# Writing out the rare rows and columns of a deformable tap, with loops only behind them

### What is the reference?

```python
off = conv(catmap, w_off) + b_off          # two offsets for each of nine taps
py = ys + ki - 1.0 + dy;  px = xs + kj - 1.0 + dx
vals = _bilinear_gather(catmap, py, px)    # bilinear, zero outside the map
conv = einsum('bckhw,ock->bohw', vals, w_def) + b_def
w = sigmoid(batch_norm(conv));  return x * w
```

### What was edited?

Rows seven to nine of the first four columns are written out as nested Ifs, with the loop only behind them. The first block beyond four columns is written out, its six first rows too; a loop over rows and one over blocks follow under Ifs of their own. The tests inside are the same as before.

```diff
                         def far_row(y, x0):
+                            dve.drain()
                             clamp(e[0], 0, held(y, RB - H, top) - 1)
...
+                        def far_columns(x0):
+                            dve.drain()
+                            for m in range(WX):
+                                clamp(part[:, m, :], 1, held(x0, RB - W, top) + (m - 1))
+                            clamp(hats[:, bass.ds(odd, 1), WX, :], 1, held(x0, RB - W, top) + (WX - 1))
+                            dve.drain()
+                            v.scalar_tensor_tensor(hat(0, WX - 1), ...)
+                            v.scalar_tensor_tensor(hat(WX - 1), ...)
+                            dve.drain()
+                            far_rows(0, x0, WY)
...
+                        def far_rows(q, x0, stop):
+                            with dve.If(ylo + q <= yhi):
+                                if q < stop:
+                                    far_row(ylo + q, x0)
+                                    far_rows(q + 1, x0, stop)
+                                else:
+                                    with dve.Fori(stop, REACH) as n:
+                                        with dve.If(ylo + n <= yhi):
+                                            far_row(ylo + n, x0)
...
-                        with dve.If(ylo + WY <= yhi):
-                            dve.drain()
-                            with dve.Fori(WY, REACH) as q:
-                                with dve.If(ylo + q <= yhi):
-                                    far_row(ylo + q, xlo)
+                        far_rows(WY, xlo, WY + 3)
                         with dve.If(xlo + WX <= xhi):
-                            dve.drain()
-                            with dve.Fori(1, NBX) as bx:
-                                x0 = xlo + WX * bx
-                                with dve.If(x0 <= xhi):
...
-                                    with dve.Fori(0, REACH) as q:
-                                        with dve.If(ylo + q <= yhi):
-                                            far_row(ylo + q, x0)
+                            far_columns(xlo + WX)
+                            with dve.If(xlo + 2 * WX <= xhi):
+                                with dve.Fori(2, NBX) as bx:
+                                    with dve.If(xlo + WX * bx <= xhi):
+                                        far_columns(xlo + WX * bx)
                         dve.drain().then_inc(s_tap, 1)
```

More of the change, by code:

```diff
@@ L1883, in far_row @@
                             dve.drain()
+                        def far_columns(x0):
[4 more added lines that the diff above has]
+                            dve.drain()
+                            v.scalar_tensor_tensor(hat(0, WX - 1), part[:, 0:WX - 1, :], 1.0, part[:, 1:WX, :],
+                                                   ALU.add, ALU.subtract)
+                            v.scalar_tensor_tensor(hat(WX - 1), part[:, WX - 1, :], 1.0, hat(WX), ALU.add, ALU.subtract)
+                            dve.drain()
+                            far_rows(0, x0, WY)
                         for columns, chosen in ((WX, xlo + (WX - 1) <= xhi), (WX - 1, xhi <= xlo + (WX - 2))):
@@ L1887, in _ @@
                                 rows_of(0, columns)
-                        dve.wait_ge(s_hat, NHAT * k + NHAT)
-                        with dve.If(ylo + WY <= yhi):
-                            dve.drain()
-                            with dve.Fori(WY, REACH) as q:
-                                with dve.If(ylo + q <= yhi):
-                                    far_row(ylo + q, xlo)
-                        with dve.If(xlo + WX <= xhi):
-                            dve.drain()
-                            with dve.Fori(1, NBX) as bx:
-                                x0 = xlo + WX * bx
-                                with dve.If(x0 <= xhi):
[L1900 to L1908, removed]
-                                    with dve.Fori(0, REACH) as q:
-                                        with dve.If(ylo + q <= yhi):
-                                            far_row(ylo + q, x0)
```

### What does the profiler show before the change?

One profiled execution on the slowest core, in us unless ns is written; L12 is line 12 of the kernel. 1 busy time (PEld: TensorE's weight loads), 2 busy tenths in 40 slices (PEclk: granted clock), 3 DMA queues, 4 the chain that ended last, 5 costly groups with the idle time before them and its releaser, 6 DMA issues. The chain is left out here.

```text
span 4581.2 us, 80559 instructions
## 1 busy us (share of the span) xinstructions
PE 3673.3 (80%) x31993; PEld 1530.3 (33%) x31993; DVE 3305.6 (72%) x4227; ACT 1333.8 (29%) x2243; POOL 1655.3 (36%) x1023
## 2 busy tenths in 40 slices
PE   4989898989898989999999999999999764253113
PEld 2434343333333333333333333333333221121000
DVE  3959595959595969696868686878686713988644
ACT  1323232222222222323232223232323213254128
POOL 2626261616161626252525353534342104132000
PEclk9999999999999999999999999999999865677555
DMA  2020202020202020202020202121212144000119
GB/s 52 23 52 22 52 21 53 21 52 21 52 22 52 23 52 22 54 20 54 20 54 20 54 21 54 26 50 27 43 18 41 27 91 122 7 21 14 42 44 374
DMA packets 102741, 216.51 MB, mean 47 GB/s; under 512 B 46488, under 2 KB 83864, under 8 KB 94712
## 3 DMA queue, kind: packets, MB, share of 16 engines
q1 hardware_dynamic: 88600, 172.04, 14.3%
q10 hardware_dynamic: 13728, 38.97, 5.5%
HBM read 72.61 MB, written 60.87 MB: 29 GB/s over the span
## 5 line engine op out<-in xcount | busy, mean ns | idle before, releaser
L1046 DVE TENSOR_TENSOR prods<-pb,windows 128x896 f32<-128x896 f32 x1792 | 1834.7, 1082 | 124.7 <-PE pb L1281 115.6
L1303 PE MATMUL po<-prods,w 64*64 64x448 f32 x14784 | 1749.5, 543 | 12.1 <-ACT taken L776 7.4
L1281 PE MATMUL pb<-parts,sel_p 64*64 64x448 bf16 x7168 | 794.3, 370 | 59.4 <-DVE prods L1046 55.9
L1303 PEld LDWEIGHTS po<-prods,w 64*64 64x64 f32 x14784 | 643.3, 134 | 334.6 <-issue 143.8
L640 POOL TENSOR_SCALAR x_bin<-x_in,bin_s,bin_t 64x784 bf16<-64x784 f32 x240 | 715.9, 2983 | 46.6 <-issue 46.6
L1281 PEld LDWEIGHTS pb<-parts,sel_p 64*64 64x64 bf16 x7168 | 233.8, 106 | 877.9 <-DVE prods L1046 711.8
L776 ACT ACTIVATE taken<-po 64x448 f32<-64x448 f32 x224 | 120.7, 539 | 1065.8 <-PE po L1303 1064.5
L1376 PE MATMUL po<-prods,wdyn 128*64 128x448 f32 x1792 | 353.8, 545 | 13.5 <-DVE x_cur L991 6.9
L649 POOL TENSOR_TENSOR rest<-hat 64x448 f32<-64x448 f32 x112 | 127.4, 1138 | 530.7 <-ACT hat L735 530.7
L1223 PE MATMUL po<-x_bin,w 128*64 128x448 bf16 x2880 | 308.6, 374 | 0.0
L619 POOL TENSOR_TENSOR rstd<-var_eps,neg_half 128x1 f32<-128x1 f32 (+1 forms) x49 | 29.3, 599 | 763.7 <-DVE var_eps L907 761.1
(11 more groups left out here) (178 smaller groups left out, 4114.3 us busy)
## 6 DMA issues: line engine op xcount, KB each, us to landing
x_in<-in_x SPq DMA_DIRECT2D x112, 224.0 KB, 2.8
x_scratch<-x_cur SPq DMA_DIRECT2D x16, 1568.0 KB, 5.1
out<-y SPq DMA_DIRECT2D x16, 1568.0 KB, 18.4
front<-x_scratch SPq DMA_DIRECT2D x12, 1568.0 KB, 13.7
prods<-windows ACTq DMA_DIRECT2D x128, 97.5 KB, 6.2
prods<-windows SPq DMA_DIRECT2D x128, 97.5 KB, 6.7
im<-map_scratch SPq DMA_DIRECT2D x72, 101.4 KB
parts<-high SPq DMA_DIRECT2D x448, 14.0 KB, 1.8
```

What stands on the lines that cost most here:

```text
L1046: v.tensor_tensor(duo_slots(c, t).rearrange("p h (r c) -> p h r c", c=W), pb2[(i * BC + c * NDUO + t) % 2][:, :, 0:CH] .rearrange("p h (r ...
L1281: last = mm(bank(i, n, place(t, half))[s * C:(s + 1) * C, :], sel_p[rows_of, 8 * s + t % 8, :], parts[number % 2][rows_of, t // 8, :], sta ...
L1303: last = mm(po[s != half][half * C:(half + 1) * C, 0:CH], w1[rows_of, k, :], at_q, start=q == half, stop=q == NGROUPS - 1)
```

### What were the times without the change?

| | |
|---|---|
| median of three runs | 4578.16 us (4573.12 to 4582.35) |
| profiled execution, its own time | 4582.93 us |
| its span | 4581.2 us |
| VectorE busy, whole span | 3305.6 us (72%) |
| TensorE busy, whole span | 3673.3 us (80%) |
| first and last start of the copy on L1915, one for each tap | 3940.1 and 4429.9 us |
| granted TensorE clock, 4277 to 4320 us | 0.50 |

### What did the forecast say?

The prediction took VectorE to set the end of the sampling stage, with one long hole of 75.81 us. Its sum was 4578 - 75 + 2, about 4505 us, range 4495 to 4518.

### Faster or slower?

The kernel now needs 0.75% less time.

The changed kernel takes 4545.39 us (median of five runs, 4532.42 to 4545.88) against 4578.16 us before; the ratio is 0.9925, with a 95% interval of 0.9908 to 0.9942. That is 33 us or 0.7% faster, where 73 us were forecast, and outside the forecast range. The profiled execution took 4545.88 us, its span is 4544.0 us.

A forecast was written before the change was run, and what follows sets the result against it.

The forecast's parts named there:

- The empty passes fill the hole: VectorE, sampling stage, before the L1915 copy: 110 empty row and 27 block passes fill 75.81 us; 75 us go.
- Nothing that runs beside the hole takes its place: Sampling stage: TensorE has finished its chunks, ScalarE is released by the same signal, the gate stage only starts earlier.
- Some time comes back between the far rows: Between the three far rows on VectorE, where the loop's end is missing: some 0.4 us comes back, twice.
- If longer jumps cost 0.3 us more, nine taps add 3 us.: Every tap jumps over eighteen far-row copies instead of two; at 0.3 us more each, nine taps add 3 us.
- the sum: The forecast's total for the kernel: 4578 - 75 + 2, about 4505 us.
- The 0.35 us per tap: Idle before L1915 in the eight other taps of the old kernel, 2.8 us together, false tests and jumps included.
- The strongest way to end slower: Jumps or tap loop's way back stall for instruction fetching, over 8.4 us in nine taps: 4585 us; slower: 0.02.

### Why was the prediction half right and its time wrong?

The main cause of the outcome is two effects of opposite sign. The empty passes of two loops, 75.8 us of doing nothing, are gone; with the old loops cut to the one block and three rows that these inputs need, and no code added, the kernel took 4502.0 us, 77 us less than before. But the written-out rows made VectorE's tap loop grow from 311 to 659 instructions, and its code has to be fetched again in every tap: queue 14, which carries instructions, moved 56 packets in the sampling stage where it moved 5 before. That gives 43 us back, the distance from 4502.0 to the measured 4545.4.

**The empty passes fill the hole, 0.54 and 0.61 us each, and lie on the path.** Right. The hole of 75.8 us became 3.2 us, and cutting the passes alone brought 77 us.

**Nothing that runs beside the hole takes its place.** Right. With the loops cut, the stage's end and the kernel's moved by the whole amount.

**Some time comes back between the far rows, where the loop's end is missing.** Right, and small: the idle time before the clamps that open these rows went from 2.0 to 1.1 us.

**"If longer jumps cost 0.3 us more, nine taps add 3 us."** This is the step that failed. The jump over the far code costs 3 us in every tap: from its test at 4392.1 to the drain behind it at 4395.1 us, where 0.2 us lay before. Over nine copies that is 31.5 us of idle time instead of the 3.4 us with the loops cut. The way back of the tap loop, which the sum left out, costs 2.8 us more in eight taps: idle before the range reductions, which open each tap, went from 28.9 to 51.0 us. The entry to the far block costs 2.5 us, once. The 0.35 us per tap read from the kernel before was true, but for a loop whose code was all held, that is, kept on the chip from one round to the next, and it could not be carried over to one of twice the length.

**The strongest way to end slower was named as a stall for the fetching of instructions, of which no row showed a sign.** The mechanism was real. It needed 8.4 us per tap to cancel the gain, and the jump and the way back together cost about 6 us. Ending slower had a chance of 2%, and the sum held nothing for such a stall: all the added code stood in it with 2 us, and was worth 43. That it is the fetching, and not the changed tests, is shown by dead code: 346 instructions that never run, put in the old loop, made it 40 us slower (ratio 1.0093) and raised the instruction packets of queue 14 from 154 to 205, the very number of the changed kernel. The same code behind the loop cost one stall of 3.0 us and moved the time by nothing clear of its interval (1.0008, 0.9997 to 1.0020).

Length alone does not decide; the place counts too. With only 46 dead instructions inside, the old kernel lost 36 us. With the loop untouched and moved by 55 instructions it lost 48 us, of which about 24 are a separate effect: its 137 empty passes took 0.18 us more each. The loop before the change ended at VectorE's instruction 11464 and paid no stall; loops ending at 11513 and 11519 paid 21.9 and 21.6 us on the way back, and the second of them has the same 311 instructions. The Trainium skill states in "Runtime: NRT & Kernel Launch", section Instruction fetch mechanics, that most engines hold two blocks of 256 instructions and that "A taken branch whose target isn't in the current 2-page window forces a DMA fetch of the target page before execution can continue". By that rule a loop of 311 or 360 instructions fits or not by where it lies, and one of 659 fits nowhere; the traces agree in all these cases. The two further packets of 8 KB on queue 14 for the one stall behind the loop, both between 4431 and 4436 us, also agree with its block of 16 KiB. Where the edges of the blocks lie, and the window's size itself, was not measured here.

**The range calculation gives some of it back.** The prediction had no such term. L1793, an operation on four partitions, takes 0.15 us when GpSimd is idle and up to 3 us when it is clamping the next offsets. Before the change, in VectorE's timeline:

```profile
4159.33 2.92 DVE L1793 TENSOR_TENSOR lim<-lim,whole 4x1 f32<-4x1 f32 x1
```

with GpSimd in the same tap at

```profile
4158.16 5.47 POOL L1650 TENSOR_SCALAR raw<-raw 128x1568 f32<-128x1568 f32 x1 [0.16 <-issue]
```

and after the change

```profile
4181.41 1.18 DVE L1793 TENSOR_TENSOR lim<-lim,whole 4x1 f32<-4x1 f32 x1
```

with GpSimd at

```profile
4178.50 5.47 POOL L1650 TENSOR_SCALAR raw<-raw 128x1568 f32<-128x1568 f32 x1 [0.16 <-issue]
```

In both, L1793 ends 4.09 us after GpSimd's operation began (4162.25 and 4182.59); VectorE, late from its stalls, merely starts its wait later. In another tap of the changed kernel it came later still, 4.32 us after GpSimd's start at 4069.80, and did not wait at all:

```profile
4074.12 0.15 DVE L1793 TENSOR_TENSOR lim<-lim,whole 4x1 f32<-4x1 f32 x1
```

The later starts took 8.2 us off L1793. L1847 lost 3.9 us of busy time beside it, in the same taps' first rows; that this has the same cause is argued and was not tried. The Trainium skill, "SBUF — State Buffer", section "SBUF: two separate sides", has the two engines share one pair of ports as an exclusive lock. The blocking agrees with this trace; that it should last for the whole of GpSimd's operation does not, at 4.09 of the 5.47 us recorded, but spans on GpSimd are rough.

The terms close: against the kernel with the loops cut, the changed one has +28.1 us of idle time before the copies, +22.1 before the reductions, +2.7 and -0.9 before the clamps, +1.1 before L1847, and -7.7 and -3.9 us of busy time in L1793 and L1847. That is 41.5 us, beside 43.4 us between the medians.

### What carries over to other kernels?

Empty passes under a false test are worth removing: a pass cost 0.54 to 0.61 us here, and their number times that price was the gain. But what replaces them should not lengthen the loop around them: once that loop no longer lies within held code, it pays in every round, for code that never runs too. Rare cases written out belong outside the hot loop where that can be had; that was not tried here. Before trusting a comparison of two such loops, compare the packets of the instruction queue, and look at the idle time before the first operation after a long jump and after the way back; a shift of 55 instructions ahead of a loop was worth 1% by itself, about half of it in slower empty passes.

### What did the runs show of the hardware?

- With code added to the loop, the jump forward cost VectorE 2 to 3.3 us a tap on average and the way back 2.8 us; in the loop that was only moved, the jump cost 1.8 to 2.2 us in four taps and 0.35 us in four. Before the change 0.2 us lay between the test and the drain behind the jump.
- The loss comes in a step: 46, 148 and 346 dead instructions in the loop made the kernel 36, 26 and 40 us slower, and the sampling stage, from its first copy to its last, 28, 31 and 40 us longer.
- An unchanged loop of 311 instructions paid no stall when it began at instruction 11153 and paid 21.6 us on its ways back when it began at 11208. The small loops inside it took 0.18 us more per empty pass after the same move; that they then lay across a block's edge is the likely reason, but wasn't tried.
- A VectorE operation of 0.15 us on four partitions took up to 3 us beside a GpSimd operation on 128 partitions, and then ended 4.09 us after that one's start, whenever it had begun itself; begun 4.32 us after that start, it took 0.15 us.
